# Layer 2's keys projected in layer 1's slot stage, kept in device memory, and fetched by batch

**Profiler page.** How to read it: one execution, slowest core, us unless ns; L and a number is a source line. 1 busy time by engine, 2 the same in 40 slices (tenths; PEclk the granted TensorE clock), 3 DMA queues, 4 the chain that set the end, 5 groups by cost and what they waited for, 6 DMA issues and landing times. The chain is left out here.

```text
span 3862.0 us, 77246 instructions
## 1 busy us (share of the span) xinstructions
PE 2987.0 (77%) x24429; PEld 2127.0 (55%) x24438; DVE 2346.0 (61%) x5118; ACT 1646.6 (43%) x2756; POOL 1205.2 (31%) x1311
## 2 busy tenths in 40 slices
PE   5996999999889960799049999995655799823980
PEld 4884222222268850799038888884333577623970
DVE  5887565655345562344665555556998798852652
ACT  3774888989534420233013333332444466500110
POOL 1111555655324415300511221111000677433005
PEclk9997999999989985899569999998777899966995
DMA  2001444435230042222210000000000433322223
GB/s 96 15 15 48 122 123 118 128 112 133 81 126 15 15 149 75 65 71 70 83 59 8 5 7 5 7 7 15 1 0 0 183 110 114 113 81 86 91 90 120
DMA packets 179724, 266.53 MB, mean 69 GB/s; under 512 B 22528, under 2 KB 129152, under 8 KB 173440
## 3 DMA queue, kind: packets, MB, share of 16 engines
q1 hardware_dynamic: 167152, 230.74, 19.1%
q0 software_dynamic: 12432, 34.10, 2.8%
HBM read 194.49 MB, written 61.87 MB: 66 GB/s over the span
## 5 line engine op out<-in xcount | busy, mean ns | idle before, releaser
L2182 ACT ACTIVATE params<-L0f_Z,params 128x1024 f32<-128x1024 f32 x512 | 533.0, 1113 | 95.5 <-PE L0f_Z L2239 95.3
L2158 POOL TENSOR_TENSOR L0f_mixed<-L0f_mixed,L0f_gated 128x512 f32<-128x512 f32 x240 | 323.0, 1346 | 307.3 <-DVE L0f_gated L2404 305.9
L2239 PE MATMUL L0f_Z<-params,L0f_w_stacked 128*128 128x512 f16 x1024 | 299.3, 391 | 41.1 <-ACT params L2182 23.2
L2404 DVE SCALAR_TENSOR_TENSOR L0f_gated<-L0f_O,params 128x512 f32<-128x512 f32 x240 | 180.0, 750 | 224.1 <-PE L0f_O L2248 198.9
L833 POOL TENSOR_TENSOR L2x_probs<-L2x_probs,L2x_recip_den 128x512 f32<-128x512 f32 x128 | 132.1, 1043 | 585.1 <-DVE L2x_recip_den L1040 585.1
L2248 PE MATMUL L0f_O<-params 128*32 128x512 f32 x2048 | 277.0, 613 | 0.5 <-ACT params L2182 0.5
L2239 PEld LDWEIGHTS L0f_Z<-params,L0f_w_stacked 128*128 128x128 f16 x1024 | 71.1, 99 | 298.0 <-ACT params L2182 258.2
L1868 ACT ACTIVATE L1ftiles_hidden<-L1ftiles_H,L1ftiles_b_tile 128x128 f32<-128x128 f32 x292 | 83.4, 369 | 305.8 <-PE L1ftiles_H L1891 305.8
L1038 DVE TENSOR_REDUCE L2x_recip_den<-L2x_probs 128x4 f32<-128x512 f32 x128 | 86.9, 679 | 199.8 <-ACT L2x_probs L857 199.8
L857 ACT ACTIVATE L2x_probs<-L2x_probs 128x512 f32<-128x512 f32 x128 | 80.3, 628 | 206.3 <-DVE L2x_probs L1032 206.3
L1987 POOL DMA_INDIRECT L1fcombine_gathered<-rows_out_dram,L1f_slots x64 | 61.6, 963 | 291.3 <-PEq L1969 258.7
(11 more groups left out here) (508 smaller groups left out, 7559.7 us busy)
## 6 DMA issues: line engine op xcount, KB each, us to landing
params<-gates_dram SPq DMA_DIRECT2D x512, 128.0 KB, 3.1
params<-side_dram SPq DMA_DIRECT2D x32, 1024.0 KB, 5.0
rows_in_dram<-L1froute_zero SPq DMA_DIRECT2D x2, 4864.0 KB, 23.5
L1ftiles_rows<-rows_in_dram SPq DMA_DIRECT2D x76, 128.0 KB, 2.0
rows_in_dram<-L3froute_zero SPq DMA_DIRECT2D x2, 4864.0 KB, 22.9
L3ftiles_rows<-rows_in_dram SPq DMA_DIRECT2D x76, 128.0 KB, 2.0
rows_out_dram<-L1ftiles_outputs SPq DMA_DIRECT2D x72, 128.0 KB, 1.7
rows_out_dram<-L3ftiles_outputs SPq DMA_DIRECT2D x72, 128.0 KB, 1.7
```

Source lines behind the costliest of these rows:

```text
L2158: pool.tensor_tensor(acc[:, b.slot, m % KT, :], acc[:, b.slot, m % KT, :], tmp[:, m % 2, :], ALU.add).then_inc(mixed, 1)
L2182: act.activation(hid[:, n % 4, :, :], Z[:, n % 2, :, :], ACT.Gelu, bias=w["b1"][:, n // 4:n // 4 + 1]).then_inc(hid_ready, 1)
L2239: mm = pe.matmul(Z[:, n % 2, s, :], w1s[:, e, :], stack[:, b.slot, t, 2 * half + s, :], start=True, stop=True)
L2404: dve.scalar_tensor_tensor(out=out, in0=O[:, m % 2, :], scalar=w["b2"][:, e:e + 1], in1=gb[:, e % AHEAD, m % KT, :], op0=ALU.add, op1=ALU. ...
```

**Starting point.**

- time, median of 3 runs: 3848.06 us (3845.46 to 3849.7)
- profiled execution: its time, its span: 3863.81 us, 3862.0 us
- mean granted TensorE clock: 0.889
- PE busy: 2987.0 us, 77%
- DVE busy: 2346.0 us, 61%
- ACT busy: 1646.6 us, 43%
- POOL busy: 1205.2 us, 31%
- L1f's place and scatter: about 1451 to 1562 us of the span
- L2x: about 1965 to 2669 us of the span

**Task.**

```python
# layer 1, feed-forward: each row goes to 2 of 8 experts
logits = jnp.einsum('bsd,de->bse', x, Wg) + bg
topk_vals, topk_idx = jax.lax.top_k(logits, TOP_K)
...
# layer 2, cross attention: 16 heads of 64 columns
qh = (q @ Wq).reshape(B, Sq, N_HEADS, D_K).transpose(0, 2, 1, 3)
kh = (k @ Wk).reshape(B, Sk, N_HEADS, D_K).transpose(0, 2, 1, 3)
vh = (v @ Wv).reshape(B, Sk, N_HEADS, D_V).transpose(0, 2, 1, 3)
scores = jnp.einsum('bhqd,bhkd->bhqk', qh, kh) / jnp.sqrt(jnp.float32(D_K))
probs = jax.nn.softmax(scores, axis=-1)
out = jnp.einsum('bhqk,bhkd->bhqd', probs, vh)
out = out.transpose(0, 2, 1, 3).reshape(B, Sq, N_HEADS * D_V)
return out @ Wo
```

**Modification.** Layer 2's keys no longer are projected in L2x. `place` of L1f (and only that one, `keys_ahead`) now has 32 "halves": for each pair of batches (G = 2) and each half of the columns, PE makes 4 tiles of 128 key columns x 256 context rows in four PSUM banks, ACT copies each tile, scaled, to one of two buffers `keys`, and SP stores the buffer (512 KB, 4 KB a partition) to the new device-memory tensor `keysT`. SP also loads the context in pieces of 256 KB, two buffers. PE and ACT do the first half ahead of their part of the slot computation, and the other 31 behind it. The scatter's 64 DMAs move into the same block, in both L1f and L3f: POOL begins when DVE has written `slot` (semaphore `placed`), and the separate block is gone.

In L2x SP fetches a batch's keys (512 KB) to `kT`. The bank tables lose k0 and k1, ACT instead of DVE empties the values, and the turns of PE, ACT and DVE are written in another order.

```diff
-    tables = [uses([("k0", 2), ("q0", 2), ("v0", 2), ("xT", 3)]), uses([("k1", 2), ("q1", 2), ("v1", 2), ("proj", 0)])]
+    tables = [uses([("q0", 2), ("v0", 2), ("xT", 3)]), uses([("proj", -1), ("q1", 2), ("v1", 2)])]
...
+            def load_keys(b):
+                sp.dma_start(kT[:, b.slot, :, :].rearrange("p (h t) q -> p h (t q)", h=2),
+                             sh.dram["keysT"][:, :, bass.ds(b.n, 1), :].rearrange("p h a x -> p h (a x)")).then_inc(keys_loaded[b.slot], 16)
...
+                sp.wait_ge(scored, (b.n - 2) * 2 + 2)
+                load_keys(b)
...
-                pe.wait_ge(banks.emptied(f"k{k}"), banks.until_emptied(f"k{k}", b))
+                pe.wait_ge(keys_loaded[b.slot], (b.round + 1) * 16)
...
         def _(dve):
...
-                if holds(r, -1):
-                    add_out(r.plus(-1))
-                if ahead:
-                    invert_sums(nxt, 0)
-                    invert_sums(nxt, 1)
-                    center(nxt, 2)
-                    invert_sums(nxt, 2)
-                    center(nxt, 3)
-                    invert_sums(nxt, 3)
-                if holds(r, 3):
-                    norm_row(r.plus(3))
-                if keys:
-                    empty_values(far, 0)
-                    empty_values(far, 1)
-                    center(far, 0)
-                    center(far, 1)
-                if holds(r, 3):
-                    empty_rows(r.plus(3))
+                if holds(r, 0):
+                    invert_sums(r, 2)
+                if ahead:
+                    center(nxt, 0)
+                if holds(r, 0):
+                    invert_sums(r, 3)
+                if ahead:
+                    center(nxt, 1)
+                if rows:
+                    empty_rows(far)
+                if ahead:
+                    invert_sums(nxt, 0)
+                    center(nxt, 2)
+                    invert_sums(nxt, 1)
+                if holds(r, 3):
+                    norm_row(r.plus(3))
+                if holds(r, -1):
+                    add_out(r.plus(-1))
+                if ahead:
+                    center(nxt, 3)
...
+                load(0)
+                load(1)
+                for n in range(HALVES):
+                    g, half = n // 2, n % 2
+                    if half and g + 2 < HALVES // 2:
+                        sp.wait_ge(projected, KTILES * (n + 1))
+                        load(g + 2)
+                    sp.wait_ge(keys_out, KTILES * (n + 1))
+                    sp.dma_start(sh.dram["keysT"][:, half, G * g:G * (g + 1), :],
+                                 keys[:, n % 2, :, :, :].rearrange("p j t q -> p j (t q)")).then_inc(keys_stored[n % 2], 16)
+                for k in range(2):
+                    sp.wait_ge(keys_stored[k], HALVES // 2 * 16)
...
+            pool.wait_ge(placed, 1)
+            for b in range(BATCH):
+                for k in range(2):
+                    pool.indirect_dma_start(out=rows_in, out_offset=bass.IndirectOffsetOnAxis(ap=slot[:, k, b:b + 1], axis=0),
+                                            in_=kept[:, b, :], in_offset=None).then_inc(scattered, 16)
+            pool.wait_ge(scattered, 2 * BATCH * 16)
...
+                for t in range(KTILES):
+                    act.wait_ge(projected, KTILES * n + t + 1)
+                    if n >= 2 and t == 0:
+                        act.wait_ge(keys_stored[n % 2], n // 2 * 16)
+                    act.activation(keys[:, n % 2, :, t, :], K[:, t, :].rearrange("p (j q) -> p j q", j=G), ACT.Copy,
+                                   scale=0.125).then_inc(keys_out, 1)
...
+                pe.wait_ge(ctx_loaded[g % 2], (g // 2 + 1) * 16)
+                for t in range(KTILES):
+                    if n:
+                        pe.wait_ge(keys_out, KTILES * (n - 1) + t + 1)
+                    tile = half * KTILES + t
+                    for k in range(KT):
+                        mm = pe.matmul(K[:, t, :], wk[:, k, tile * P:(tile + 1) * P], cT[:, g % 2, k, :], start=(k == 0), stop=(k == KT - 1))
+                    mm.then_inc(projected, 1)
```

More of the change, by code:

```diff
@@ L802, in deep_attention_phase @@
         banks = Banks(core, gen, tables)
+        keys_loaded = [core.sem(f"keys{s}_loaded") for s in range(2)]
         ctx_loaded = [core.sem(f"ctx{s}_loaded") for s in range(2)]
@@ L851, in empty_projection, with empty_values @@
                     act.wait_ge(scored, (b.n - 2) * 2 + k + 1)
-                act.activation(dst, banks.at(chunk).rearrange("p (a b) -> p a b", a=BT), ACT.Copy,
-                               scale=0.125 if name == "k" else 1.0).then_inc(banks.emptied(chunk), 1)
+                act.activation(qT[:, b.slot, k * BT:(k + 1) * BT, :], banks.at(chunk).rearrange("p (a b) -> p a b", a=BT),
+                               ACT.Copy).then_inc(banks.emptied(chunk), 1)
+            def empty_values(b, k):
+                chunk = f"v{k}"
+                act.wait_ge(banks.filled(chunk), banks.until_filled(chunk, b))
+                if later(b, 1):
+                    act.wait_ge(summed, (b.n - 2) * 2 + k + 1)
+                act.activation(v[:, b.slot, k * BANK:(k + 1) * BANK], banks.at(chunk), ACT.Copy).then_inc(banks.emptied(chunk), 1)
             def exponentiate(b, g):
@@ L971, in work @@
             def work(r):
[L972 to L980, removed]
+                nxt, far = r.plus(1), r.plus(2)
+                now, ahead, rows = holds(r, 0), holds(r, 1), holds(r, 2)
+                if holds(r, -1):
+                    project_out(r.plus(-1))
+                if rows:
+                    project(far, "q", 0)
                 if ahead:
                     turn_probs(nxt, 0)
-                    turn_probs(nxt, 1)
[L984 to L988, removed]
+                if now:
+                    sum_heads(r, 1)
+                if rows:
+                    project(far, "q", 1)
+                    score(far, 0)
+                if ahead:
+                    turn_probs(nxt, 1)
+                if rows:
                     project(far, "v", 0)
-                    score(far, 0)
                     project(far, "v", 1)
                 if ahead:
-                    turn_probs(nxt, 2)
                     sum_heads(nxt, 0)
@@ L996, in work @@
                     turn_rows(r.plus(3))
-                if now:
-                    project_out(b)
+                if ahead:
+                    turn_probs(nxt, 2)
+                if rows:
+                    score(far, 1)
+                if ahead:
+                    turn_probs(nxt, 3)
             sh.wait_params(pe, phase)
@@ L1587, in experts_phase @@
         route(nc, sh, phase, w, c, kept, lg, rows_in, next_phase)
-        place(nc, sh, phase, c, lg[:, :, :], gate, slot, share, expert)
-        with ExitStack() as inner:
-            stage = Core(nc, inner, phase + "scatter")
-            scattered = stage.sem("rows_scattered")
-            with nc.Block() as block:
-                @block.gpsimd
-                def _(pool):
-                    for b in range(BATCH):
-                        for k in range(2):
-                            pool.indirect_dma_start(out=rows_in, out_offset=bass.IndirectOffsetOnAxis(ap=slot[:, k, b:b + 1], axis=0),
-                                                    in_=kept[:, b, :], in_offset=None).then_inc(scattered, 16)
-                    pool.wait_ge(scattered, 2 * BATCH * 16)
+        place(nc, sh, phase, c, lg[:, :, :], gate, slot, share, expert, kept, rows_in, next_phase)
         compute_tiles(nc, sh, phase, w, c, expert, rows_in, rows_out, relu, NF)
@@ L1725, in place @@
             "place_step", "logits_exped", "logits_centered", "chosen_ready", "tokens_counted"))
+        placed, scattered = core.sem("slots_ready"), core.sem("rows_scattered")
+        keys_ahead = next_phase == "L2x"
+        if keys_ahead:
+            G, KTILES, T = 2, 4, 2 * P
+            HALVES = BATCH // G * 2
+            wk = sh.params(next_phase)["wk"]
+            cT = core.sb("ctxT", [P, 2, KT, T])
+            keys = core.sb("keysT", [P, 2, G, KTILES, P])
+            K = core.ps("K", [P, KTILES, BANK])[:, :, 0:T]
+            projected, keys_out = core.sem("keys_projected"), core.sem("keys_out")
+            ctx_loaded = [core.sem(f"ctx{k}_loaded") for k in range(2)]
+            keys_stored = [core.sem(f"keys{k}_stored") for k in range(2)]
@@ L1740, in _ @@
             pe.matmul(C[:, :], c["ones"], flat, start=True, stop=True).then_inc(counted, 1)
+            if keys_ahead:
+                for n in range(1, HALVES):
+                    project_keys(n)
         @block.vector
```

77 lines of the change are left out of this document (46 added, 31 removed).

**Effect.** New time over old: 0.9683, so faster.

The changed kernel took 3725.59 us (median of 4 runs, 3723.72 to 3727.05), the kernel before on the same chip 3848.88 (4 runs, 3845.46 to 3851.77): ratio 0.9683, 95% interval 0.9671 to 0.9696, or -123 us where -107 was forecast.

A forecast was written before the change was run, and what follows sets the result against it. It read stage by stage: PE bounds L2x but idles in L1f's scatter. L2x -120, slot stage +16 and L3f -3.3 sum to -107 us, so 3848 becomes 3741 us, range 3725 to 3780.

The forecast's parts named there:

- slot stage: L1f's slot computation and scatter, which gain the key products: +16 us, between +9 and +45.
- L3f: In L3f the scatter starts as soon as the slots are there: -3.3 us.
- the forecast's own range: Whole kernel: 3728 to 3760 us for the main forecast of 3741, given chance 0.70.
- better than every bound: Whole kernel: a measured time below 3728 us, chance 0.03.
- the layout: L2x's new PE turn laid out piece by piece: 17.35 us, no new stall, closest waits about 2 us to spare.
- I take 5: L2x: 5 of the 19 us spent filling and draining the pipeline would be saved.
- my bound of 11: L2x: the most that could be saved of the 19 us of filling and draining, 11 us.
- 3 us for stalls that come and go: Slot stage: allowance of 3 us for passing stalls on key stores, as the margin was thin.
- The store's 4.3 us on average: Slot stage: estimated time for a key store to land, close to 5 us for every second one.
- The turnaround: Rival: key stores of 6 to 8 us pace the slot stage; 3751 to 3783 us, chance 0.16.
- the margin of 5.2: Slot stage: 5.2 us left for a store from issue to landing; each microsecond above costs 16 us.
- No gain: Rival: DMA traffic makes the slot stage grow by what L2x saves, over 123 us; chance 0.03.

The follow-up runs named there:

- the old order without keys: Changed kernel with L2x's PE, ACT and DVE turns back in the earlier order, key products still gone, values emptied by DVE: 3784.8 us, ratio 0.9845.
- the merged scatter alone: Kernel before with only the scatter moved into place's block in L1f and L3f, no key moved: 3840.32 us, ratio 0.9985.
- the new order with keys: Kernel before with the scatter in place's block and L2x's new turn order, ACT emptying values, key products left in L2x: 3826.36 us, ratio 0.9948.
- the values emptied by DVE: Changed kernel with L2x's two value copies given back from ACT to DVE: 3720.75 us, ratio 0.9683.
- the last experiment: Changed kernel with 26 halves of key products in the slot stage, none ahead of the slots, and six in combine: 3711.27 us, ratio 0.9649.
- four halves in `combine`: Changed kernel with the last four of 32 halves of key products moved from the slot stage into L1f's combine: 3717.29 us, ratio 0.9665.

**Why the prediction was right, and where its sizes were off.**

| term | forecast | measured in the traces |
|---|---|---|
| key products out of 32 turns | -114.6 | 32 x (20.93 - 17.31) = -115.8 |
| L2x, fill and drain | -5 | 6.2 - 16.5 = -10.3 |
| slot stage | +16 | 121.65 - 111.58 = +10.1 |
| L3f | -3.3 | POOL 0.53 us behind the slots, before 3.8: -3.3 |
| tiles' start | none | -2.6, cause open |
| sum | -107 | -121.9 (medians -123.3) |

The mechanism was right, stage by stage. That the time still fell into the range was luck: 3725.59 lies 0.6 us above its lower end and below 3728, where the forecast's own range begins, in the case "better than every bound" that was given 0.03. Fill and drain, the slot stage and the tiles' start came out 5, 6 and 2.6 us better than forecast, all on the same side.

**L2x** went by the layout: PE without a gap, 17.30 us against 17.35. The text took the new order as given and did not say what the old one would do; the old order without keys shows that half of L2x's gain rests on it.

**The mis-sized terms.** "I take 5" of fill and drain was 10.3 of 16.5 by PE's products (12.7 of the 18.9 in the trace of the merged scatter alone), at my bound of 11; the new order with keys shows that it is the order's. The "3 us for stalls that come and go" were none: PE has no gap in the stage. The store's 4.3 us on average, and close to 5 for every second one, were 3.5 and 4.1 (with the values emptied by DVE), and the scatter's part in them is 0.2 to 0.3. In the same stage 31 halves take 3.45 us each and not 3.55 (-3), the tail behind PE is 4.0 us and not 5.4 (-1.4), the second half begins 10.4 us into the stage and not 9.3 (+1.1), and the slots come 3.6 us late and not 2.3. The first half ran almost wholly at the lower clock (6.5 us, granted 0.53), while the row that I used for it (5.33, granted 0.70) had seen the clock rise inside it. So POOL did not start a microsecond earlier but 0.3 us later in the stage, which costs nothing here, because PE ends last, but is what the last experiment gets back.

**The tiles' start** was no term at all. From the tiles' first DMA to `combine`'s first gather it takes 281.5 us in place of 284.05, and the clock rises sooner. Windows of the tiles' first 15 us, after, and then before:

```profile
1572.00:1587.00 15.00, 11.83 (x70) 10.84 (x71) 6.94 (x13) 3.43 (x12) 14.67 (x19) 0.77 0.20 60
```

```profile
1562.00:1577.00 15.00, 10.35 (x44) 9.39 (x45) 4.90 (x9) 2.29 (x8) 13.64 (x18) 0.54 0.14 44
```

PE is idle for 6 us ahead of the tiles and not for 106, but that this is the reason is not shown, and two runs speak against it. With the merged scatter alone and with the new order with keys PE idles equally long there (102.1 and 102.2 us); the stretch takes 284.05 and 281.25. Their windows, in this order:

```profile
1558.70:1573.70 15.00, 11.85 (x53) 10.71 (x54) 5.31 (x10) 2.28 (x8) 14.71 (x20) 0.57 0.14 44
```

```profile
1557.00:1572.00 15.00, 11.89 (x72) 10.72 (x72) 8.24 (x13) 3.43 (x12) 14.70 (x19) 0.79 0.20 61
```

With four halves in `combine` the pause was 10.8 us and the clock rose as late as before, with six 11.8 and it rose early. So the cause stays open, and the 2.6 us may not be the change's own. About 1.4 us of the difference stay unexplained, within the runs' spread.

**The rivals.** The turnaround was rightly a threshold, and near: the slowest store on record in this slot stage (values emptied by DVE) landed in 4.4 us, 0.8 under the margin of 5.2. It bit only with twice the stores. The landing grew with the load, 3.0 us at 0.51 busy, 3.3 at 0.74 and 4.9 at 0.96; the 0.7 us that I had read from the earlier trace rows came from loads of two different tensors. The Trainium skill, "DMA: Bandwidth & Descriptors", section "Latency and other measured facts", has the fixed part of a DMA shrink with lighter load of the memory; the traces agree in direction, but the 1.8 us estimated from it came only with the doubled stores, and queueing explains them as well. "No gain" was far: 0.75 busy at 273 GB/s.

**What to carry to other kernels.**

When work leaves an engine that bounds a stage, ask what stood behind that work: lay the old order out without it and look for the transposes, copies and divisions that it had covered, since half of L2x's gain here needed a new order. Work moved beside a serial queue (64 scatters of 1.27 us) is free up to that queue's end and its tail, as the last experiment shows within 1.2 us; what goes beyond belongs into the next idle stretch. What is put ahead of a short dependent chain, to fill a pause, can delay the chain, and its price there is that of the lower clock: one half of 6.5 us made the slots 3.6 us late.

**What the runs showed of the hardware that was not expected.**

- 64 scatters took 80.9 to 81.5 us with nothing beside them, with the stores, and with twice the stores at 0.96 DMA busy: POOL's issue, and not the load of the DMA engines, sets their pace.
- The DMA engines moved 359 GB/s over 115 us in the mix of doubled stores, loads and scatter, more than the 328 of the earlier trace rows.
- A store of 512 KB landed in a median of 2.6 us without the scatter beside it and 3.05 with it, and behind a context load in 3.9 and 4.1.
- Behind the 64 scatters a DRAIN instruction of POOL at the block's end takes 5.28 us, in L1f and L3f and in every run.
